# Banks for expert pairs, and the place of combines, in a gated recurrence with a mixture of experts

## What was changed

The last two dense tiles get their own list of banks for the pairs, which takes in the two `rec` banks and bank 0. For the other dense tiles pair 2 goes to bank 3 instead of bank 2, so `x_transposed` no longer waits for it. The pairs 5 to 7 of the last tile move from iteration 18 to iteration 17. The last nine duos run three to a slot in slots 0 to 2 of iteration 16, instead of two to a slot in slots 0 to 4. The combines of routed tiles 3 to 10 get slots of their own between additions. The splitting of W2 is done in iterations 2 to 4 (three experts, three, two) instead of 2 to 5 (two each).

```diff
-        B_PAIR = [4, 1, 2, 5, 4, 5, 5, 1]
+        REC = 6
+        B_PAIR = [[4, 1, 3, 5, 4, 5, 5, 1]] * (TILES - 2) + [[4, 1, 3, 5, 2, REC, REC + 1, 5], [4, 1, 3, 5, 2, 0, REC, REC + 1]]
+        def pair_bank(n, m):
+            at = B_PAIR[m][n]
+            return bank[at] if at < REC else flat(rec[at - REC][:, :, :])
...
-              + [(15, slot) for slot in (1, 2, 4)] + [(16, slot) for slot in range(5) for _ in range(2)][:9])
+              + [(15, slot) for slot in (1, 2, 4)] + [(16, slot) for slot in range(3) for _ in range(3)])
-        COMBINE = {11: (0,), 12: (1, 2), 16: (3, 4), 17: (5, 6), 18: (7, 8, 9, 10)}
+        COMBINE = {(11, 6): (0,), (12, 6): (1, 2), (16, 1): (3, 4), (16, 5): (5, 6), (17, 2): (7,), (17, 4): (8,), (17, 7): (9, 10)}
...
 (TensorE, x_transposed)
-                if k.dense(f - 4):
-                    pe.wait_ge(pair_used[2], k.nth(f - 4))
...
 (TensorE, slot 0)
+                if e == TILES - 2:
+                    pe.wait_ge(y_ready, len(AT))
+                    pair(5, e)
+                    pair(6, e)
+                    pe.wait_ge(pair_used[3], k.nth(e))
+                    pair(7, e)
...
 (TensorE, slot 5)
                     pair(1, d)
-                    pe.wait_ge(inp_ready, min(k.n(a), TILES))
-                    if k.dense(e):
+                    if k.has(a):
+                        pe.wait_ge(gt_ready, k.n(a))
+                    else:
+                        pe.wait_ge(lg_ready, k.n(d))
+                        pe.wait_ge(y_ready, evacuated(TILES - 1, 1))
+                    if e == TILES - 2:
                         pe.wait_ge(pair_used[2], k.nth(e))
...
 (TensorE, slot 6)
+                if d == TILES - 1:
+                    pe.wait_ge(pair_used[4], k.nth(e))
+                    pair(4, d)
+                    pe.wait_ge(acc_ready, k.n(d))
+                    pair(5, d)
+                    pe.wait_ge(pair_used[5], k.nth(e))
+                    pair(6, d)
+                    pe.wait_ge(pair_used[6], k.nth(e))
+                    pair(7, d)
...
 (TensorE, slot 7, before the logits)
+                    if k.dense(d):
+                        pe.wait_ge(pair_used[2], k.nth(d))
...
 (ScalarE)
-                if 2 <= i <= 5:
-                    w2_high(2 * (i - 2))
+                if 2 <= i <= 4:
+                    w2_high(3 * (i - 2))
...
 (VectorE)
+            def combined_at(i, slot):
+                if i >= TILES:
+                    for t in COMBINE.get((i, slot), ()):
+                        combine_first(t)
+                        combine_second(t)
...
-                add_pair(7, e, k)          (end of slot 4)
+                if e < TILES - 1:          (start of slot 4)
+                    add_pair(7, e, k)
+                combined_at(i, 4)
...
                 add_pair(4, d, k)
-                if i >= TILES:
-                    for t in COMBINE.get(i, ()):
-                        combine_first(t)
-                        combine_second(t)
+                if d == TILES - 1:
+                    add_pair(5, d, k)
+                    add_pair(6, d, k)
+                    add_pair(7, d, k)
+                combined_at(i, 7)
```

More of the change, by code:

```diff
@@ L401, in duo_bank @@
                 if i == TILES - 1:
-                    return bank[{1: 3, 2: 2, 4: 3}[slot]][:, :]
+                    return bank[{1: 3, 2: 2, 4: 2}[slot]][:, :]
                 return bank[{0: 5, 1: 3, 2: 5, 3: 4, 5: 5}[slot]][:, :]
@@ L517, in iteration @@
                     cleared((i - 1) // 3, (i - 1) % 3)
-                for t in COMBINE.get(i - 1, ()):
+                for t in sum((COMBINE.get((i - 1, slot), ()) for slot in range(STEPS)), ()):
                     store_out(t)
@@ L533, in _ @@
             run(sp, iteration)
-            for t in COMBINE[LAST - 1]:
-                store_out(t)
             for n in range(2):
@@ L605, in pair @@
                 q, s = n // 2, n % 2
-                last = token_product(bank[B_PAIR[n]][:, :],
+                last = token_product(pair_bank(n, m)[:, :],
                                      lambda part, kc: split["w2"][part][:, kc, 2 * q:2 * q + 2, :].rearrange("p e c -> p (e c)"),
@@ L813, in duos_at @@
                         pe.wait_ge(inp_ready, TILES)
-                        pe.wait_ge(pair_used[2], first.nth(i - 3))
                     elif i == TILES - 1 and slot == 4:
-                        pe.wait_ge(y_ready, evacuated(i, 1))
+                        pe.wait_ge(y_ready, evacuated(i, 2))
                     elif slot == 2 and (i, 0) in DUOS:
@@ L841, in iteration @@
                     pe.matmul(bank[5][:, 5:6], ones[:, :], wmax[:, 5:6], start=True, stop=True).then_inc(wsum_done, 1)
-                if k.dense(e):
+                if k.dense(e) and e < TILES - 2:
                     pe.wait_ge(pair_used[3], k.nth(e))
                     pair(5, e)
+                if e == TILES - 2:
[4 more added lines that the diff above has]
+                    pair(7, e)
                 recurrence(i, 1, k)
@@ L878, in iteration @@
                 duos_at(i, 3)
-                if k.dense(e):
-                    if k.has(d):
-                        pe.wait_ge(hid_ready, k.n(d))
+                if k.dense(e) and e < TILES - 2:
+                    pe.wait_ge(hid_ready, k.n(d))
                     pe.wait_ge(pair_used[1], k.nth(e))
@@ L891, in iteration @@
                         pe.wait_ge(x1_ready, k.n(c))
-                    if k.dense(e):
+                    if k.dense(e) and e < TILES - 2:
                         pe.wait_ge(pair_used[4], k.nth(e))
+                    if e == TILES - 2:
+                        pe.wait_ge(pair_used[0], k.nth(e))
                     pe.wait_ge(hid_hi, k.n(d))
@@ L904, in iteration @@
                 if k.dense(d):
-                    if k.dense(e):
-                        pe.wait_ge(pair_used[7], k.nth(e))
-                    pair(1, d)
-                    pe.wait_ge(inp_ready, min(k.n(a), TILES))
[L909 to L915, removed]
+                    if k.dense(e) and e < TILES - 2:
+                        pe.wait_ge(pair_used[7], k.nth(e))
+                    if e == TILES - 2:
+                        pe.wait_ge(pair_used[1], k.nth(e))
+                    pair(1, d)
+                    if k.has(a):
[3 more added lines that the diff above has]
+                        pe.wait_ge(y_ready, evacuated(TILES - 1, 1))
+                    if e == TILES - 2:
+                        pe.wait_ge(pair_used[2], k.nth(e))
+                    pair(2, d)
+                    if (i, 2) in DUOS and i < TILES - 1:
+                        pe.wait_ge(y_ready, evacuated(i, 2))
+                    if k.dense(e):
+                        pe.wait_ge(pair_used[7 if e == TILES - 2 else 6], k.nth(e))
                     pair(3, d)
@@ L926, in iteration @@
                     feature_product(bank[B_SHA], "sh", xn2_s[c % 2], True).then_inc(sha_done, 1)
-                if k.dense(d):
+                if k.dense(d) and d < TILES - 2:
                     pe.wait_ge(pair_used[0], k.nth(d))
                     pair(4, d)
+                if d == TILES - 2:
+                    pe.wait_ge(y_ready, evacuated(TILES - 1, 4))
+                    pair(4, d)
+                if d == TILES - 1:
+                    pe.wait_ge(pair_used[4], k.nth(e))
+                    pair(4, d)
+                    pe.wait_ge(acc_ready, k.n(d))
[4 more added lines that the diff above has]
+                    pair(7, d)
                 recurrence(i, 7, k)
@@ L948, in iteration @@
                         pe.wait_ge(lg_ready, k.n(d))
-                        pe.wait_ge(y_ready, evacuated(TILES - 1, 4))
+                    if k.dense(d):
+                        pe.wait_ge(pair_used[2], k.nth(d))
                     for s in range(HALVES):
@@ L1218, in iteration @@
                 y_evacuated_at(i, 6)
+                if 2 <= i <= 4:
+                    w2_high(3 * (i - 2) + 1)
                 if i == 1:
@@ L1228, in iteration @@
                     act.activation(flat(sil_s[:, :, :]), bank[B_SHA][:, :], ACT.Silu, scale=in_un[:, 0:1]).then_inc(sil_s_ready, 1)
-                if 2 <= i <= 5:
-                    w2_high(2 * (i - 2) + 1)
+                if 2 <= i <= 3:
+                    w2_high(3 * (i - 2) + 2)
             run(act, iteration)
@@ L1295, in add_pair @@
                     dve.wait_ge(pair_used[n - 2], k.nth(m))
-                dve.scalar_tensor_tensor(out=o, in0=bank[B_PAIR[n]][:, 0:D], scalar=wts[m % 2][:, s, 2 * q:2 * q + 1],
+                dve.scalar_tensor_tensor(out=o, in0=pair_bank(n, m)[:, 0:D], scalar=wts[m % 2][:, s, 2 * q:2 * q + 1],
                                          in1=o, op0=ALU.mult, op1=ALU.add).then_inc(pair_half, 1)
                 dve.wait_ge(pair_half, k.pairs(m, n))
-                dve.scalar_tensor_tensor(out=o, in0=bank[B_PAIR[n]][:, D:2 * D], scalar=wts[m % 2][:, s, 2 * q + 1:2 * q + 2],
```

(22 more changed lines are left out.)

## What the kernel has to compute

```python
def step(carry, xs):                      # 128 times, 32 x 256
    r = decay * r + kt * vt
    inp = (qt * r).reshape(B, D) @ Wi.T + bi
    gate = sigmoid(inp @ Wg.T + bg)
    state = tanh((gate * state + (1 - gate) * inp) @ A.T + inp @ Bm.T)
    out = state @ Wo.T + bo
...
x = x + tanh(g_xattn[0]) * recurrence(layernorm(x), ctx, ctx)
fx = layernorm(x).reshape(S, C)           # 4096 tokens
shared_out = swiglu(fx @ w_shared_in) @ w_shared_out
top_val, top_idx = top_k(softmax(fx @ w_gate + gate_bias), 2)
hid = swiglu(fx @ w1_shared)
for e in range(8):
    routed_out += wdense[:, e:e+1] * (hid @ w2[e])
x = x + tanh(g_ffn[0]) * (shared_out + routed_out)
```

## The kernel as it stood

| | before |
|---|---|
| median of 3 runs | 502.77 us (500.86 to 505.42) |
| profiled execution | 503.73 us, span 502.0 us |
| TensorE (PE) busy | 437.6 us, 87% of the span |
| VectorE (DVE) busy | 372.6 us, 74% |
| ScalarE (ACT) busy | 220.8 us, 44% |
| GpSimd (POOL) busy | 180.1 us, 36% |

### Its profile

One profiled execution on the slowest core, in us unless ns is written; L12 is line 12 of the kernel. 1 busy time (PEld: TensorE's weight loads), 2 busy tenths in 40 slices (PEclk: granted clock), 3 DMA queues, 4 the chain that ended last, 5 costly groups with the idle time before them and its releaser, 6 DMA issues.

```text
span 502.0 us, 12178 instructions
## 1 busy us (share of the span) xinstructions
PE 437.6 (87%) x4344; PEld 355.7 (71%) x4344; DVE 372.6 (74%) x1318; ACT 220.8 (44%) x518; POOL 180.1 (36%) x217
## 2 busy tenths in 40 slices
PE   5987799999897889999998899989799997989761
PEld 4874678888776778888777798878576764866320
DVE  2687989789987976768978777797378566536866
ACT  3554557567554445555556364635133131232100
POOL 3012304132463713021667553325144242544710
PEclk9999899999998999999999999999899998999976
DMA  7785052241514174743231596943011095582422
GB/s 163 212 205 146 3 146 45 94 111 40 148 52 140 67 156 107 138 106 80 81 106 43 112 202 171 181 128 116 21 34 53 26 215 120 133 213 97 152 80 104
DMA packets 99531, 57.05 MB, mean 114 GB/s; under 512 B 72080, under 2 KB 90000, under 8 KB 99472
## 3 DMA queue, kind: packets, MB, share of 16 engines
q1 hardware_dynamic: 95120, 44.72, 37.3%
q0 software_dynamic: 4352, 11.54, 7.7%
HBM read 23.22 MB, written 24.51 MB: 95 GB/s over the span
## 4 chain that ended last, share of the span: by engine, by line
PE 48%; DVE 29%; issue 7%; ACT 3%; DMA 3%; POOL 3%; SPq 0%; DVEq 0%; POOLq 0%; ACTq 0%
PE bank L580 15%; PE bank L569 10%; PE bank L627 6%; PE rec L713 5%; DVE u_hi L1278 4%; PE rec L594 4%; DVE u_full L1280 3%; DMA raw_w<-hrows 2%; DVE r L1381 2%; PE rec L599 2%; PE bank L852 2%; ACT state L969 2%; DVE hs L1607 2%; PE rec L627 1%; DVE ret L1394 1%
## 5 line engine op out<-in xcount | busy, mean ns | idle before, releaser
L969 ACT ACTIVATE state<-rec 128x64 f32<-128x64 f32 x128 | 36.6, 286 | 180.0 <-PE rec L599 179.9
L1278 DVE SCALAR_TENSOR_TENSOR u_hi<-gt,state 128x64 f16<-128x64 f32 x127 | 41.9, 330 | 76.5 <-ACT state L969 76.0
L1833 POOL DMA_INDIRECT hrows<-hid_rows,slots_i x44 | 49.5, 1125 | 78.6 <-ACT state L969 47.6
L594 PE MATMUL rec<-u_hi,a_hi 128*128 128x32 f16 x512 | 47.9, 195 | 18.7 <-DVE u_hi L1278 18.5
L1846 POOL DMA_INDIRECT yg<-yrows,slots_i x44 | 45.2, 1027 | 50.6 <-ACT state L969 33.0
L594 PEld LDWEIGHTS rec<-u_hi,a_hi 128*128 128x128 f16 x512 | 37.0, 98 | 27.8 <-DVE u_hi L1278 23.6
L594 PE MATMUL rec<-u_hi,a_lo 128*128 128x32 f16 x512 | 47.5, 194 | 0.0
L580 PE MATMUL bank<-w_hi,hid_hi 128*128 128x512 f16 x80 | 32.1, 401 | 9.7 <-DVE raw_w L1299 9.1
L599 PE MATMUL rec<-u_lo,a_hi 128*128 128x32 f16 x512 | 36.4, 194 | 2.0 <-DVE u_lo L1283 1.1
L1280 DVE SCALAR_TENSOR_TENSOR u_full<-gt,state 128x64 f32<-128x64 f32 x127 | 37.8, 298 | 0.0
L1776 POOL TENSOR_TENSOR hs_lo<-hs,hs_hi 128x512 f16<-128x512 f32 x15 | 17.4, 1157 | 55.8 <-ACT hs_hi L1170 55.8
(11 more groups left out here) (291 smaller groups left out, 1408.3 us busy)
## 6 DMA issues: line engine op xcount, KB each, us to landing
x_sb<-in_x_dram SPq DMA_DIRECT2D x16, 256.0 KB, 3.3
c_sb<-in_ctx_dram SPq DMA_DIRECT2D x64, 64.0 KB, 3.2
xr_sb<-in_x_dram SPq DMA_DIRECT2D x16, 256.0 KB, 3.9
hrows<-zeros SPq DMA_DIRECT2D x4, 1024.0 KB, 6.0
yrows<-squares_w SPq DMA_DIRECT2D x16, 256.0 KB, 3.3
yrows<-squares_sh SPq DMA_DIRECT2D x15, 256.0 KB, 3.0
raw_w<-in_L_ffn_w_dram SPq DMA_DIRECT2D x8, 256.0 KB, 5.0
out_dram<-raw_w SPq DMA_DIRECT2D x8, 256.0 KB, 2.4
```

The source lines that it names most:

```text
L594: pe.matmul(o[:, oc, :], w[:, kc, oc * P:(oc + 1) * P], u_hi[t % 2][:, kc, :], start=False, stop=False, skip_group_check=True)
L969: act.activation(step_of(state[i % 2], t), step_of(rec[i % 2], t), ACT.Tanh, scale=1.0 / PSCALE).then_inc(st_ready, 1)
L1278: dve.scalar_tensor_tensor(out=u_hi[p][:, :, :], in0=gate, scalar=1.0, in1=old, op0=ALU.add, op1=ALU.mult).then_inc(uh_ready, 1)
L1833: pool.indirect_dma_start(hrows[q % 2], bass.IndirectOffsetOnAxis(ap=slots_i[q][:, at:at + 1], axis=0), hid_rows[t % 6][:, s, :, :].rearra ...
```

## A guess before measuring

VectorE and its hand-offs were taken to set the end behind the recurrence. 502.8 - 8 (tail) - 2 (transposition) + 1 (duos) was given as 491.8 us; keeping 1 us less gain, 493.0 us, range 487.5 to 499 us.

## Timing with the edit

Faster: a run takes 4.0% less time than it did.

The changed kernel takes 482.8 us (median of four runs, 482.33 to 483.91) against 502.93 us; the ratio is 0.9601, with a 95% interval of 0.9554 to 0.9648. The profiled execution took 483.19 us, its span 481.4 us.

The account below looks back on a forecast made before the run.

Parts of the forecast that it names:

- the tail: Stretch behind the recurrence's last tanh, 73 us before: should give 8 us, with 1 us taken back for the duos.
- For the W2 parts I count nothing.: W2 splitting moved to iterations 2 to 4 of the recurrence: counted as worth nothing.
- The wait of the transposition: In the recurrence, the transposition in bank 2 loses a 3.0 us wait; counted as 2 us.
- banks of their own: Last two dense tiles: products no longer alternate with additions, worth 4.5 us of the two blocks' 10.7 us.
- the 3.5 us counted for two of them in idle time: Combines 3 and 4 move to slot 1 of iteration 16, where VectorE idles: 3.5 us leave the last stretch.
- The duos three to a slot: Last nine duos in iteration 16: TensorE waits for their rows and products queue behind; 1 us taken back.
- The feared way to be slower: Last stretch: duos hold both last tiles 8 us, combines 5 and 6 the shared product 3.5 us: 507 us (slower: 0.03).

## Looking back

### Why the prediction was wrong

The direction was right, and so was roughly the size of the tail. The forecast was 493 us and the time 482.8 us. The prediction said that the change acts mostly behind the recurrence; in the profiled executions 14.4 of 20.6 us lie in the recurrence, which was given 2 us. The main cause of the measured outcome: three delays inside the recurrence went away, and with those three parts of the change alone (the splitting of W2, the bank of pair 2, the place of the addition of pair 7) the kernel took 488.4 us instead of 503.6 us (15.2 of the 20.1 us). The steps of the recurrence depend on each other, so a delay of one step is a delay of the end. The sum was also added up wrongly: 502.8 - 8 - 2 + 1 is 493.8 us, not 491.8 us, and with the 1 us that was then given back the forecast would have been 494.8 us, still further from the measured time.

- "For the W2 parts I count nothing." This step failed; the term was put at nothing without a reason. Moving only the splitting of W2 into iterations 2 to 4 took the kernel from 504.4 to 498.4 us. GpSimd's subtractions run beside VectorE's step operations, which then last until the subtraction ends (1.59 us instead of 0.27 us). TensorE, which waits for the step, ran at a mean granted clock of 0.79 in the 5 us behind this, and at 1.00 where the splitting was moved. And GpSimd's wait of 8.15 us for ScalarE put one subtraction beside the next iteration's first step and held the scatters behind it, so that a later subtraction met another step. When only ScalarE's half was moved, the wait was gone but two subtractions ran back to back, the step operation took 2.69 us, and the kernel came down only to 502.1 us. What an operation costs is not told by its own engine's idle time, but by whom it holds.

- The wait of the transposition, 3.0 us, was counted as 2 us, as the steps might wait for something else. This term was mis-sized: they waited for nothing else, and the lower clock behind the wait was left out. Pair 2 in another bank, alone, took the kernel from 504.4 to 498.4 us. The slot of the transposition shrank by 4.7 us (9.85 to 5.15 us), as TensorE had run at a mean granted clock of 0.79 behind the wait. Another 1.7 us came from iteration 15, where a wait of 2.06 us stayed but the granted clock around it was 1.00 instead of 0.72. Why the clock stayed up there is open.

- The earlier place of the addition of pair 7 was not in the sum at all. It stood in the diff as one moved line on VectorE. Alone it took the kernel from 504.4 to 499.3 us: bank 1 was freed behind some 3 us of routing arithmetic, and the products that wait for it stood still for 1.1 us in iteration 14 and 2.1 us in iteration 15, with the slower clock after the second.

- The tail was forecast 7 us shorter and became 6.2 us shorter in the profiled executions, but not for the reasons given, so the agreement is largely luck. With the three parts of the recurrence alone it was already 2.0 us shorter; the cause of that is open. The forecast put 4.5 us on banks of their own. With the old banks put back for the last two tiles the kernel took 483.4 us, no different from 482.8 us. The waits of TensorE for additions did go (6.7 us), but the pairs that could now run earlier were placed in front of the product that the last tile depends on, so that its hidden rows came 2.7 us later, counted from the last tanh; and VectorE, which must do all the additions, ends last either way.

- The combines carried the tail. With their new places added to the three parts, and nothing else, the time fell from 488.4 to 484.3 us (7 us by the ratios to the kernel before, 0.9716 and 0.9576), against the 3.5 us counted for two of them in idle time. With the combines of tiles 3 to 10 late again the changed kernel took 485.6 us, 2.8 us more.

- The duos three to a slot were taken as 1 us lost. With two to a slot the changed kernel took 480.9 us, some 2 us less, at the edge of what the runs separate. In the profiles TensorE's wait for the transposed rows is 0.9 us shorter with two; whether the order of the products makes the rest is open.

- The feared way to be slower, that the duos hold back the last tiles by 8 us and early combines the shared product by 3.5 us, did not happen: TensorE waited 1.55 us for the rows of the duos, and the shared product waited 1.26 us for an addition that stands behind combines 5 and 6.

What was left out is that the changed kernel is not at its limit: with duos two to a slot, two combines in an earlier idle stretch, and the last pairs behind the product that the last tile needs, it took 478.0 us, and 477.7 us with a third combine moved forward.

### What to carry to other kernels

In a chain of dependent steps, price every wait in that stage by what the step lost, from step to step, not by the length of the wait: here 3.0 us of waiting were 4.7 us of step, as the products behind it ran at a lower clock, and a stretched operation of another engine did the same. Look for moved single lines in a diff, as an operation at the end of a queue may be what frees a buffer. And products with buffers of their own gain nothing where they are then put in front of something that the end depends on: here 6.7 us of waits went and the time stayed. To move an engine's work into its idle time pays only where that engine sets what follows: two combines moved so by themselves gained nothing (483.0 against 482.8 us), as products set that stretch.

### What the runs showed of the hardware

A VectorE operation with two operands in SBUF was held for the length of a GpSimd subtraction beside it: 0.27 us became 1.59 us beside one of 1.17 us and 2.69 us beside two of 2.27 us together. The Trainium skill, "SBUF — State Buffer" (section "Who interferes with whom"), says that such a VectorE instruction and a GpSimd instruction that reads SBUF exclude each other for a whole instruction; the durations agree. By the records the VectorE operation began 0.3 us ahead of the subtraction in both cases and still ended with it, so the order of the starts does not show who holds the other.
